# Constant bf16 matmuls behind the first-pass score tiles of the first two pairs

### What is the reference?

```python
xn = _layernorm(x, axis=-1)
# global attention, per batch and head, D = 16, t = 1024
q = q / math.sqrt(D)
scores = jnp.einsum('bhqd,bhkd->bhqk', q, k)
scores = jnp.where(causal[None, None], scores, -jnp.inf)
attn = jax.nn.softmax(scores, axis=-1)
out = jnp.einsum('bhqk,bhkd->bhqd', attn, v)
# ...
x = x + attention(xn) + local_layers(xn)
```

### Which lines change?

Behind each of the 9 first-pass tiles of pairs 0 and 1, TensorE runs two matmuls of a constant 128x128 bf16 identity with a constant 128x512 bf16 matrix into the bank of `ps_o`. They wait for nothing and signal nothing, and their result is not read. `ident_bf` and `causal` exist in the kernel before.

```diff
@@ attend, the tensor block
+            def stay_busy():
+
+                for _ in range(2):
+                    pe.matmul(ps_o[:], ident_bf[:], causal[:], start=True, stop=True)
+
             for j in range(2):
                 pe.wait_ge(loaded[j], LOADS)
                 for k in range(TILES2):
                     scores(0, j, k)
+                    stay_busy()
                 if j == 0:
                     turn_maxima(0, 0)
             for j in range(RING):
```

More of the change, by code:

```diff
@@ L107, in build @@
                 attend(nc, inner, tensor, psum, sem, w_qkv, w_o, w_raw, weights_in, q_parts, k_parts, neg_max, attn_out,
-                       ident, values, qs, ks, vs, causal, shared, loaded, qk_stored)
+                       ident, ident_bf, values, qs, ks, vs, causal, shared, loaded, qk_stored)
         with ExitStack() as ctx:
@@ L521, in attend @@
 def attend(nc, ctx, tensor, psum, sem, w_qkv, w_o, w_raw, weights_in, q_parts, k_parts, neg_max, attn_out,
-           ident, values, qs, ks, vs, causal, shared, loaded, qk_stored):
+           ident, ident_bf, values, qs, ks, vs, causal, shared, loaded, qk_stored):
     prob = [tensor(ctx, f"prob{n}", [P, 2, CHUNK]) for n in range(BUFFERS)]
```

### Where does the old version spend its time?

How to read it: one execution, slowest core, us unless ns; L and a number is a source line. 1 busy time by engine, 2 the same in 40 slices (tenths; PEclk the granted TensorE clock), 3 DMA queues, 4 the chain that set the end, 5 groups by cost and what they waited for, 6 DMA issues and landing times.

```text
span 2015.7 us, 42248 instructions
## 1 busy us (share of the span) xinstructions
PE 1796.6 (89%) x14144; PEld 1358.8 (67%) x14144; DVE 1481.0 (73%) x4478; ACT 1178.1 (58%) x2748; POOL 855.2 (42%) x863
## 2 busy tenths in 40 slices
PE   6659999999948999999986999689999999779998
PEld 5544444444426777777765888567777777668888
DVE  5448999999917888888864555388888888656553
ACT  3215888888845677677672333267677677623332
POOL 2001333333315545545533444155555555336454
PEclk9876999999979999999997999899999999989999
DMA  5752333333221110110002221210110110033330
GB/s 166 237 183 75 67 70 75 74 74 73 53 75 54 32 33 26 31 33 27 28 20 97 63 63 53 78 31 25 33 33 25 33 33 23 21 107 91 96 95 32
DMA packets 120925, 127.82 MB, mean 63 GB/s; under 512 B 13588, under 2 KB 104488, under 8 KB 120632
## 3 DMA queue, kind: packets, MB, share of 16 engines
q1 hardware_dynamic: 120760, 125.72, 21.6%
HBM read 83.12 MB, written 42.49 MB: 62 GB/s over the span
## 4 chain that ended last, share of the span: by engine, by line
PE 36%; DVE 26%; issue 5%; ACT 2%; DMA 1%; POOL 1%; DVEq 0%; SPq 0%; ACTq 0%; POOLq 0%
DVE plain L1670 9%; PE l_ps_k L403 8%; PE l_ps_s L1420 6%; PE l_ps_o L1332 6%; DVE plain L1680 5%; PE l_ps_s L1309 4%; PE l_ps_o L403 3%; PE l_ps_h L403 3%; PE l_ps_s L1290 3%; DVE plain L1734 2%; DVE plain L1657 2%; DVE rounded L1686 2%; DVE plain L1653 2%; PE l_ps_q L403 1%; DVE plain L1676 1%
## 5 line engine op out<-in xcount | busy, mean ns | idle before, releaser
L813 ACT ACTIVATE prob<-ps_t 128x512 f32<-128x512 f32 x576 | 313.2, 598 | 68.5 <-PE ps_t L737 63.4
L1502 ACT ACTIVATE plain<-plain 128x256 f32<-128x256 f32 x512 | 254.8, 499 | 76.0 <-DVE plain L1670 75.9
L1091 POOL TENSOR_TENSOR plain<-plain 128x512 f32<-128x512 f32 x128 | 130.9, 1043 | 299.5 <-DVE plain L1680 299.0
L403 PE MATMUL l_ps_k<-wqkv_s,rounded 128*128 128x512 f32 x768 | 216.7, 418 | 35.4 <-DVE plain L1657 24.1
L874 DVE CUSTOM_DVE_ANT_0 ps_s<-ps_s,causal 128x512 f32<-128x512 f32 (+3 forms) x512 | 235.1, 522 | 8.8 <-PE ps_s L698 5.7
L1083 POOL TENSOR_TENSOR plain<-plain 128x512 f32<-128x512 f32 x128 | 160.0, 1273 | 143.8 <-PE l_ps_s L1290 92.6
L595 POOL TENSOR_SCALAR_AFFINE_SELECT prob<-prob 128x256 f32<-128x256 f32 x256 | 99.5, 407 | 285.3 <-ACT prob L813 285.3
L403 PEld LDWEIGHTS l_ps_k<-wqkv_s,rounded 128*128 128x128 f32 x768 | 136.8, 191 | 94.4 <-DVE plain L1657 38.6
L763 PE MATMUL ps_o<-prob,vs 128*32 128x256 f32 (+1 forms) x2816 | 189.5, 359 | 2.8 <-issue 1.0
L1085 POOL TENSOR_TENSOR plain<-plain,l_minus_half 128x16 f32<-128x16 f32 x64 | 186.4, 2913 | 0.2
L880 DVE TENSOR_REDUCE minus_far<-ps_s 128x1 f32<-128x512 f32 x256 | 162.0, 685 | 20.3 <-PE ps_s L698 17.2
(11 more groups left out here) (145 smaller groups left out, 3788.3 us busy)
## 6 DMA issues: line engine op xcount, KB each, us to landing
q_parts<-shared SPq DMA_DIRECT2D x32, 256.0 KB
k_parts<-shared SPq DMA_DIRECT2D x32, 256.0 KB
qs<-q_parts SPq DMA_DIRECT2D x64, 128.0 KB, 2.9
ks<-k_parts SPq DMA_DIRECT2D x64, 128.0 KB, 3.1
plain<-layer_in SPq DMA_DIRECT2D x128, 64.0 KB, 1.9
plain<-layer_in SPq DMA_DIRECT2D x64, 128.0 KB, 2.2
layer_mid<-plain SPq DMA_DIRECT2D x64, 128.0 KB, 1.7
plain<-layer_mid SPq DMA_DIRECT2D x32, 256.0 KB, 5.3
```

What stands on the lines that cost most here:

```text
L403: mm = pe.matmul(out, stationary(a, f), moving(b, f), start=n == 0, stop=n == len(steps) - 1)
L813: act.activation(buffer_of(j, n)[:, h], ps_t[:, bank_of("tile", n, h)], ACT.Exp).then_inc(p_ready, 1)
L1502: ins = act.activation(prob[p][:, h2, :], prob[p][:, h2, :], ACT.Exp, bias=minus_max[:, h:h + 1], scale=-1.0, accum_out=row_sum[:, h:h + 1])
```

### What were the times without the change?

| | |
|---|---|
| median of 3 runs | 2016.17 us |
| the profiled execution's own time | 2017.51 us |
| its span in the profile | 2015.7 us |
| mean granted TensorE clock | 0.956 |
| busy: TensorE, weight loads | 1796.6 us (89%), 1358.8 us (67%) |
| busy: VectorE | 1481.0 us (73%) |
| busy: ScalarE | 1178.1 us (58%) |
| busy: GpSimd | 855.2 us (42%) |
| chain that ended last | TensorE 36%, VectorE 26% |

### What was expected?

VectorE was taken to pace the first pass, TensorE the stretch from 165 to 190 us at the low clock. Savings of 8.5 and 1 us, less about 1.5 us of cost, gave net 8 us: 2008 us, range 2003 to 2017.

### Did it help?

Run time stayed within half a per cent, up by 0.4%.

The changed kernel takes 2023.33 us in the median (2014.57 to 2032.38, 20 runs), against 2015.76 us (2006.73 to 2030.79, 20 runs) for the kernel before. The ratio is 1.004, with a 95% interval of 1.0021 to 1.0059: slower by 4.2 to 11.9 us. The forecast was 2008 us, range 2003 to 2017.

A forecast was written before the change was run, and what follows sets the result against it.

The forecast's parts named there:

- What bounds the kernel there: First pass of pairs 0 and 1: VectorE sets the pace; from 165 to 190 us TensorE, busy 25.00 of 25.00 us.
- The step that failed: In the first pass, work on all rows brings the clock up within a few us of the first tiles.
- 48 rows: First-pass tiles use 48 rows of the array, where the added matmuls use 128.
- the rise behind four full-row transposes: Evidence at about 190 us: the clock outlasts 25 us of small-row matmuls, then rises right behind four 128-row transposes.
- The size of the cost: First pass: a tile takes TensorE about 1.6 us against VectorE's 1.25, so 0.35 us each, about 1.5 us in all.
- The saving: From 165 to 190 us: VectorE's work at the later pace takes 16.5 us in place of 25.0, 8.5 us saved.
- A smaller term: First pass of the first two pairs: tiles that come sooner save 1 us more.
- The other side: First pass: rows don't matter, clock back only at 190 us, 18 tiles pay 0.35 us, 6 us in all: 2022 us.
- The ordinary mix then holds the clock: After the rise in the first pass, the ordinary mix keeps the clock up, as it does after 190 us.

The follow-up runs named there:

- the change with the clock kept up ahead of it: The change plus 44 constant matmuls behind the last projection matmul, against the kernel before: 2023.96 us against 2017.04 us, ratio 1.0043.
- the clock kept up alone: 44 constant matmuls behind the last projection matmul, none behind the tiles, against the kernel before: 2019.94 us against 2015.67 us, ratio 1.0035.

### Why was the prediction wrong?

**The main cause.** The change made the kernel slower by 0.4% (4.2 to 11.9 us) because the 36 added matmuls ran at the low clock from first to last and took TensorE past VectorE's pace. The first pass of the first two pairs, 18 tiles, grew from 24.12 to 32.17 us, which is 1.79 us a tile instead of 1.34 (the pause between the two pairs included), and nothing behind it gave that back. With one added matmul per tile instead of two the first pass took 25.91 us, and the time was that of the kernel before (ratio 0.9994, interval 0.9971 to 1.0016). Half the work cost less than a quarter of the delay, so the delay goes not by the number of matmuls but by what exceeds VectorE's pace.

**What bounds the kernel there: right.** VectorE sets the pace of the first pass, TensorE that of the second pass while the clock is 0.50. When one burst of 16 of the same matmuls stood at the beginning of the second pass, that pass ran at 1.00 from its first tile and VectorE was busy 14.82 of 15 us there, against 16.15 of 25 us before.

**The step that failed: the added matmuls, because they work on all rows, bring the clock up within a few us of the first tiles.** They did not: the clock was 0.50 over the whole first pass, in the change and with values without zeros in place of the constants. Values are not the reason, and dense runs of the same matmuls did raise it: 16 of the same constants, back to back behind the first tile, had the clock at 1.00 inside their own 4.87 us. A pair of them, which holds TensorE for 0.97 us, in turn with a tile did not bring it up in 32 us, although the profile shows TensorE busy 5.00 of 5.00 us. "48 rows" also understates a tile: the kernel puts its two matmuls on rows 0 to 47 and 64 to 111, and in the trace of before the next instruction starts 0.59 us after such a pair begins (159.00 to 159.59 us), where it is 0.97 us for an added pair.

The prediction had taken the rise behind four full-row transposes at 189.84 us for their effect. In that trace the clock rose at 190.2 us, 0.4 us after the first of them began. In the trace of after the same four run at 198.57 us without a rise, and the clock comes up at 217.7 us in the middle of ordinary tiles:

```profile
198.57 1.12 PE L726 MATMUL ps_t<-ident,sums 128*128 128x128 f32 x4
217.64 0.51 PE L737 MATMUL ps_t<-qs,ks 50*128 50x256 f32 x4
```

So the transposes are not enough for a rise, and a rise does not need them. But they may have a part in it. At the low clock they come about every 21 us, and in five of the seven traces in which the second pass began at 0.50 the rise fell within 3 us of their start: 0.4 us in the kernel before, 0.7 us with values without zeros, 0.7 us for the change with the clock kept up ahead of it, 1.7 us with the clock kept up alone, 2.8 us with the burst behind the first tile. Without a rise they ran three times: at 198.57 us after, and at 199.85 and 221.08 us with values without zeros. With one added matmul a tile the rise came at 174.2 us, ahead of any of them. Whether they tip the clock was not tried.

**The size of the cost: the term was near, its number too small.** Forecast were 0.35 us a tile, 1.5 us in all since the rise was to come early. Measured were 8.05 us in all, 0.45 us for each of the 18 tiles. The added pair alone holds TensorE for 0.97 us, where the sum had 0.8 us from a pair of tile matmuls:

```profile
140.56 1.03 PE L789 MATMUL ps_o<-causal,ident_bf 128*128 128x512 bf16 x2
141.52 0.80 PE L698 MATMUL ps_s<-ks,qs 48*128 48x512 f32 x2
```

The Trainium skill, page "TensorE: Matmul & The Clock Gate", section "Wait — 56ns, not 53.3ns?", gives 426.7 ns from start to start at 512 columns while the array is cold. Two would then take 0.85 us, an estimate from that page's figure; the trace has 0.97 us, and where the other 0.12 us go was not looked into.

**The saving: right in mechanism, its size not settled, and never collected by this change.** Forecast were 8.5 us for the 25 us between 165 and 190. With a burst of 16 at the beginning of the second pass the median was 6.9 us below the kernel before (2010.15 against 2017.04 us; the ratio's interval, 0.9956 to 1.0003, just includes none), although the burst itself cost 6.2 us. That is some 13 us of saving by the medians, but the interval leaves room for anything between 6 and 15 us. A smaller term, 1 us for tiles of the first pass that come sooner, was not collected either: with the clock at 1.00 only for its first 4.5 us the pass took 23.80 us instead of 24.12.

**The other side, as it was named:** if rows don't matter and the clock comes back only at 190 us, all 18 tiles pay and the time is 2022 us. That is close to the 2023.33 us measured, and for the reason given, all tiles paying; only the price per tile was low. The range ended at 2017 us although this case stood in the text: it was given too little weight.

**The ordinary mix then holds the clock:** right for the second pass (0.50 to 1.00 once, and 1.00 up to the end of the attention), not for a first pass without added matmuls. There a clock of 1.00 was lost within about 5 us of the first tile when 44 constant matmuls had kept it up until then. With two added matmuls per tile as well, it held through pair 0 and fell in the 2 us wait for the maxima.

**The scatter.** The time varies by 20 us from run to run in both kernels, together with the mean granted clock (2005.36 us at 0.961 and 2029.66 us at 0.948 for the kernel before). The profiled executions show where most of it lies: the second pass ran 30.6 us at the low clock before and 49.2 us after. A difference of profiled spans (14.7 us here) is thus nearly twice the effect.

**Open.** Whether it is the share of full-row work or the short breaks at each change between tile and added pair that keeps the clock down was not tried separately. What raises it in the second pass, between 12 and 73 us after that pass begins, is not known.

### What carries over to other kernels?

Work that is meant to raise TensorE's clock is best tried in one unbroken stretch, directly ahead of a stage that is dense enough to hold it and that is bound by TensorE while the clock is low: of the placements tried here, this is the only one with a median below the kernel before. Spread in pieces over a stage that another engine paces, it costs what it takes beyond that engine's pace and may raise nothing. Price it at the low clock against the pacing engine's time per tile: here one piece per tile cost nothing that could be measured, and two cost 0.4%. And before one event in one trace is taken for the cause of a clock rise, look for the same event elsewhere without the rise, and for rises without the event; and then count, as a cause that is not enough by itself can still be one.

### What did the runs show of the hardware?

- A TensorE that the profile shows busy without a gap can stay at 1.2 GHz for long. With full-row values behind every tile and then the ordinary second pass it was some 105 us (from the first tile at 137.62 us to 243.0 us). Unbroken full-row matmuls had it at 2.4 GHz 2.6 us after their start in the burst behind the first tile, some 5 us after in the burst at the second pass, and 3.5 us after (111.6 to 115.1 us) in the projection of the kernel before (stretches 113 to 115 and 115 to 117 us):

```profile
113.00:115.00 2.00, 2.00 (x11) 2.00 (x10) 2.00 (x4) 0.98 (x2) 0.00 (x0) 0.50 0.94 351
115.00:117.00 2.00, 2.00 (x19) 2.00 (x19) 0.18 (x1) 0.60 (x1) 0.00 (x0) 0.97 0.53 204
```

  The Trainium skill says on the page "TensorE: Matmul & The Clock Gate", section "What's actually happening": "the default state is throttled, and activity releases the throttle." The bursts agree; the ordinary second pass at 0.50, busy 25.00 of 25.00 us, shows that busy time in the profile is not by itself the activity that releases it.
- Holding took less than raising. In the seven profiles where the second pass began at 0.50 it was there for 12 to 73 us (12 with one added matmul per tile, 31 before, 49 after, 73 with values without zeros), but in all eight 1.00, once reached, held for 365 to 410 us, to the end of the attention; two added matmuls per tile did not raise it in 32 us, but held it through pair 0, with TensorE busy 2.28 to 2.54 us of 3.
- The values made no difference that these runs show: an identity times a matrix of seven eighths zeros raised the clock in a burst, and values without zeros did not in pairs behind the tiles.
- 44 constant matmuls of 512 columns back to back took 9.67 us at 2.4 GHz, 0.22 us each.
